# Attention block and mixture of experts: ScalarE and VectorE orders in attention, and expert rows packed in blocks of 128

**Trace summary.** One profiled execution on the slowest core, in us unless ns is written; L12 is line 12 of the kernel. 1 busy time (PEld: TensorE's weight loads), 2 busy tenths in 40 slices (PEclk: granted clock), 3 DMA queues, 4 the chain that ended last, 5 costly groups with the idle time before them and its releaser, 6 DMA issues.

```text
span 1515.3 us, 44266 instructions
## 1 busy us (share of the span) xinstructions
PE 1373.4 (91%) x15839; PEld 1128.0 (74%) x15839; DVE 1080.1 (71%) x2320; ACT 921.0 (61%) x1687; POOL 719.2 (47%) x747
## 2 busy tenths in 40 slices
PE   4789889898989898658899999999999999999996
PEld 2567667676767667512798989989898989998995
DVE  5788989898989899799555555565656565656553
ACT  3677676777777775648455555555555555555553
POOL 3455555545555553300445454545555554545454
PEclk9998999999999998955899999999999999999998
DMA  4234444444444433393233333333323233333332
GB/s 163 85 115 133 125 127 120 126 123 124 127 119 127 123 96 99 118 321 130 48 48 53 50 52 52 52 52 52 51 49 54 49 53 48 54 48 53 51 53 43
DMA packets 101282, 135.15 MB, mean 89 GB/s; under 512 B 19200, under 2 KB 79776, under 8 KB 100064
## 3 DMA queue, kind: packets, MB, share of 16 engines
q1 hardware_dynamic: 73632, 93.44, 20.1%
q0 software_dynamic: 27456, 38.96, 16.2%
HBM read 72.84 MB, written 53.23 MB: 83 GB/s over the span
## 4 chain that ended last, share of the span: by engine, by line
PE 51%; issue 0%; DMA 0%; POOL 0%; ACT 0%; DVE 0%; POOLq 0%
PE pe_h L1355 25%; PE pe_y L1369 25%; PE pe_x L1337 2%; DMA rows_in<-xn_rows,idx_st 0%; POOL out_rows L1273 0%; DVE xe_T L1412 0%; ACT xe_T L1295 0%; ACT y_sb L1306 0%; POOL rows_in L1263 0%; DVE idx_st L1402 0%; POOLq L1272 0%
## 5 line engine op out<-in xcount | busy, mean ns | idle before, releaser
L1355 PE MATMUL pe_h<-xe_T,we_sb 128*128 128x256 f16 x3408 | 419.8, 273 | 1.6 <-DVE xe_T L1412 1.6
L1369 PE MATMUL pe_y<-we_sb,h_hl 128*128 x3408 | 418.1, 273 | 0.0
L1418 DVE TENSOR_TENSOR sq_sb<-r_sb 128x512 f32<-128x512 f32 x284 | 196.0, 690 | 309.0 <-ACT r_sb L1316 309.0
L1355 PEld LDWEIGHTS pe_h<-xe_T,we_sb 128*128 x3408 | 334.1, 98 | 41.3 <-issue 2.0
L1369 PEld LDWEIGHTS pe_y<-we_sb,h_hl 128*128 128x128 f16 x3408 | 333.5, 98 | 37.8
L1263 POOL DMA_INDIRECT rows_in<-xn_rows,idx_st x146 | 147.2, 1008 | 413.0 <-DVE idx_st L1402 335.2
L1273 POOL DMA_INDIRECT out_rows<-y_sb,idx_st x142 | 256.4, 1806 | 46.7 <-issue 43.1
L1316 ACT ACTIVATE r_sb<-pe_h 128x512 f32<-128x512 f32 x284 | 167.8, 591 | 147.5 <-PE pe_h L1355 147.5
L1421 DVE TENSOR_TENSOR h_hl<-sq_sb,h_hl 128x512 f16<-128x512 f32 x284 | 196.7, 693 | 11.0
L1320 ACT ACTIVATE h_hl<-r_sb 128x512 f16<-128x512 f32 x284 | 179.1, 631 | 9.1
L1306 ACT ACTIVATE y_sb<-pe_y,p_st 128x256 f32<-128x256 f32 x142 | 67.2, 474 | 186.7 <-PE pe_y L1369 177.6
(11 more groups left out here) (161 smaller groups left out, 2030.4 us busy)
## 6 DMA issues: line engine op xcount, KB each, us to landing
wp_raw<-in_w SPq DMA_DIRECT2D x64, 256.0 KB, 4.3
w_split<-wp_s SPq DMA_DIRECT2D x64, 256.0 KB, 3.4
we_sb<-w_split SPq DMA_DIRECT2D x8, 2048.0 KB, 15.0
xg<-in_x SPq DMA_DIRECT2D x16, 512.0 KB, 4.4
cg<-in_ctxT SPq DMA_DIRECT2D x16, 512.0 KB, 4.7
out_rows<-x SPq DMA_DIRECT2D x64, 128.0 KB, 2.4
xn_rows<-xn SPq DMA_DIRECT2D x64, 128.0 KB, 1.7
vw<-vw SPq DMA_DIRECT2D x32, 192.0 KB, 2.8
```

The costliest lines, as they stand in the source:

```text
L1355: i = pe.matmul(ps_h[:, c % 2, half * MT:(half + 1) * MT], weights(v, w, ci * F + f * P, P), xT[:, b, a, ci], start=(ci == 0 and w == 0 an ...
L1369: i = pe.matmul(ps_y[:, b, s, 0:D], h_hl[:, c % HR, a, half * MT + s * P:half * MT + (s + 1) * P], weights(v, w, at, D), start=(c == 0 and ...
L1418: dve.tensor_tensor(sq_sb[:, c % 2], r_sb[:, c % 2], r_sb[:, c % 2], ALU.mult).then_inc(sq_done, 1)
```

**Starting point.**

| | before |
|---|---|
| median of 3 runs | 1515.71 us (1513.03 to 1517.64) |
| profiled execution, time | 1517.11 us |
| profiled execution, span | 1515.3 us |
| TensorE busy (PE) | 1373.4 us, 91% |
| VectorE busy (DVE) | 1080.1 us, 71% |
| ScalarE busy (ACT) | 921.0 us, 61% |
| GpSimd busy (POOL) | 719.2 us, 47% |
| double tiles of the expert stage | 71 |

**Task.**

```python
# x, ctx: (64, 128, 256) f32; D = 256, 16 heads, window W = 16
Q, K, V = split(layernorm(x) @ Wq.T + bq), split(ctx @ Wk.T + bk), split(ctx @ Wv.T + bv)
scores = einsum('bhsd,bhswd->bhsw', Q, windows(K)) / sqrt(16)   # 16 positions back, causal
x = x + tanh(g_xattn) * (merge(softmax(scores) * windows(V)) @ Wo.T + bo)

xf = layernorm(x).reshape(8192, 256)
top_logits, top_idx = top_k(xf @ w_g.T, 2)
p = softmax(top_logits)
rank = position of the pair (token, choice) among those of its expert    # choice 0 of all tokens first
valid = rank < 2560                                             # int(1.25 * 8192 * 2 / 8)
buf = zeros(8, 2560, 256).at[top_idx, min(rank, 2559)].add(valid * xf)
h = square(relu(einsum('ecd,edf->ecf', buf, c_fc)))             # f = 1024
y = einsum('ecf,efd->ecd', h, c_proj)
x = x + tanh(g_ffn) * sum(y[top_idx, rank] * p * valid, axis=1)
```

**Modification.** Two things change. In attention, ScalarE makes all four normalized batches of a group one step before the group's transposes (batches 2 and 3 were made at the start of the step of the transposes), and empties the transposes' output before the second norm of an earlier batch instead of behind `weights`; VectorE does the residual, the copy of the logits and the second norm's statistics right behind `take_o` instead of behind the work on q heads and input statistics. In routing and experts, each expert begins at a multiple of 128 rows instead of 256, so that 136 blocks of 128 rows are enough, worked on in 68 double tiles of 256 rows. The two halves of a tile can belong to two experts: each half has a register of its own, and the first layer's matmuls of 256 columns become two of 128 columns.

```diff
-NT = (TOPK * N + E * (MT - 1)) // MT
+NT = ((TOPK * N + E * (P - 1)) // P + SUB - 1) // SUB
...
 # ScalarE, step(k, r) of attention
-                for base in at(r, 0):
-                    norm_out(k, base, (2, 3))
                 if valid(k, r, 1):
                     act.wait_ge(oT_ps, cnt(k, r - 1))
...
+                for base in at(r, -1):
+                    norm_out(k, base, (0, 1))
+                if not at(r, 3):
+                    for base in at(r, 0):
+                        prep(k, base, 0)
                 if valid(k, r, 2):
                     norm2(k, r - 2)
                 for base in at(r, 1):
                     ctx_hi(k, base)
                 if valid(k, r, -2):
                     weights(k, r + 2)
-                for part in (3, 2, 1, 0):
+                for part in (3, 2, 1):
                     for base in at(r, part):
                         prep(k, base, part)
+                if at(r, 3):
+                    for base in at(r, 0):
+                        prep(k, base, 0)
                 for base in at(r, -1):
-                    norm_out(k, base, (0, 1))
+                    norm_out(k, base, (2, 3))
...
 # VectorE, step(k, r) of attention
                 if valid(k, r, 0):
                     take_o(k, r)
+                if valid(k, r, 1):
+                    residual(k, r - 1)
+                if valid(k, r, 3):
+                    keep_logits(k, r - 3)
+                if valid(k, r, 1):
+                    stats2(k, r - 1)
                 for base in before_scores(r, 4):
...
-                if valid(k, r, 1):
-                    residual(k, r - 1)
-                if valid(k, r, 3):
-                    keep_logits(k, r - 3)
-                if valid(k, r, 1):
-                    stats2(k, r - 1)
                 for base in at(r, 1):
                     low_q(k, base)
...
 # routing
-    etab = sb("etab", [P, NT], I32)
+    etab = sb("etab", [P, ST], I32)
...
-        over = sr("over", [P, E, CAP // MT])
+        over = sr("over", [P, E, CAP // P])
...
-        passed, e_of = sr("passed", [P, NT, E]), sr("e_of", [P, NT])
+        passed, e_of = sr("passed", [P, ST, E]), sr("e_of", [P, ST])
...
-            then(dve.scalar_tensor_tensor(out=slot_f[:, :], in0=tbase[:, :], scalar=float(MT), in1=rank[:, :], op0=ALU.mult, op1=ALU.add))
+            then(dve.scalar_tensor_tensor(out=slot_f[:, :], in0=tbase[:, :], scalar=float(P), in1=rank[:, :], op0=ALU.mult, op1=ALU.add))
...
 # experts, TensorE
-                for ci in range(DC):
-                    for w, a in ((0, 0), (0, 1), (1, 0)):
-                        i = pe.matmul(ps_h[:, c % 2, half * MT:(half + 1) * MT], weights(v, w, ci * F + f * P, P), xT[:, b, a, ci],
-                                      start=(ci == 0 and w == 0 and a == 0), stop=(ci == DC - 1 and w == 1))
+                for s in range(SUB):
+                    lo, hi = s * P, (s + 1) * P
+                    for ci in range(DC):
+                        for w, a in ((0, 0), (0, 1), (1, 0)):
+                            i = pe.matmul(ps_h[:, c % 2, half * MT + lo:half * MT + hi], weights(v[s], w, ci * F + f * P, P), xT[:, b, a, ci, lo:hi],
+                                          start=(ci == 0 and w == 0 and a == 0), stop=(ci == DC - 1 and w == 1))
...
-                        i = pe.matmul(ps_y[:, b, s, 0:D], h_hl[:, c % HR, a, half * MT + s * P:half * MT + (s + 1) * P], weights(v, w, at, D),
+                        i = pe.matmul(ps_y[:, b, s, 0:D], h_hl[:, c % HR, a, half * MT + s * P:half * MT + (s + 1) * P], weights(v[s], w, at, D),
...
-        def expert_of(t):
+        def experts_of(t):
 
-            return pe.value_load(etab[0:1, t:t + 1] if isinstance(t, int) else etab[0:1, bass.ds(t, 1)], min_val=0, max_val=E - 1)
+            return [pe.value_load(etab[0:1, SUB * t + s:SUB * t + s + 1], min_val=0, max_val=E - 1) for s in range(SUB)]
```

More of the change, by code:

```diff
@@ L64 @@
 C_CNT = C_PB + ST + SPARE
-C_LT8 = C_CNT + CAP // MT
+C_LT8 = C_CNT + CAP // P
 C_TILE = C_LT8 + E * E
-C_COL = C_TILE + NT
+C_COL = C_TILE + ST
 C_COLR = C_COL + TOPK * B
@@ L1113, in _ @@
             dve.wait_ge(cnt_ps, 1)
-            then(dve.tensor_tensor(over[:, :, :], ps_cnt[:, 0:E].unsqueeze(2).to_broadcast([P, E, CAP // MT]),
-                                   cst[:, C_CNT:C_CNT + CAP // MT].unsqueeze(1).to_broadcast([P, E, CAP // MT]), ALU.is_gt))
+            then(dve.tensor_tensor(over[:, :, :], ps_cnt[:, 0:E].unsqueeze(2).to_broadcast([P, E, CAP // P]),
+                                   cst[:, C_CNT:C_CNT + CAP // P].unsqueeze(1).to_broadcast([P, E, CAP // P]), ALU.is_gt))
             then(dve.tensor_reduce(ntile[:, :], over[:, :, :], AX, ALU.add))
@@ L1163, in _ @@
                     hot(NB * q + j, j)
-            then(dve.tensor_tensor(passed[:, :, :], cst[:, C_TILE:C_TILE + NT].unsqueeze(2).to_broadcast([P, NT, E]),
-                                   last[:, :].unsqueeze(1).to_broadcast([P, NT, E]), ALU.is_ge))
+            then(dve.tensor_tensor(passed[:, :, :], cst[:, C_TILE:C_TILE + ST].unsqueeze(2).to_broadcast([P, ST, E]),
+                                   last[:, :].unsqueeze(1).to_broadcast([P, ST, E]), ALU.is_ge))
             dve.memset(pick[:, ST:ST + SPARE, :], 0.0)
@@ L1392, in _ @@
         for t in range(NT):
-            before, v = v, expert_of(t)
+            before, v = v, experts_of(t)
             run(t, t % 2, v, before)
@@ L1461, in pack_constants @@
     c[:, C_PB:C_PB + ST + SPARE] = N + (np.arange(ST + SPARE)[None] % SUB) * P + p[:, None]
-    c[:, C_CNT:C_CNT + CAP // MT] = np.arange(CAP // MT)[None] * MT
+    c[:, C_CNT:C_CNT + CAP // P] = np.arange(CAP // P)[None] * P
     c[:, C_LT8:C_LT8 + E * E] = (np.arange(E)[:, None] > np.arange(E)[None]).reshape(1, E * E)
-    c[:, C_TILE:C_TILE + NT] = np.arange(NT)[None]
+    c[:, C_TILE:C_TILE + ST] = np.arange(ST)[None]
     c[:, C_COL:C_COL + TOPK * B] = np.arange(TOPK * B)[None] - TOPK * B
```

**Estimate beforehand.** Behind about 726 us the prediction took TensorE to bound the kernel; -33 + 8.5 - 10 + 1 = -33.5 us gave 1482 us, range 1460 to 1520, with faster at 0.77.

**Effect.** The edit cost 14.2% of the run time.

The changed kernel takes 1730.55 us (median of 4 runs, 1730.11 to 1732.11) against 1516.48 us for the kernel before in the same sessions: 1.1417 times the time before, 95% interval 1.1403 to 1.1431, 214 us slower.

A forecast was written before the change was run, and what follows sets the result against it.

The forecast's parts named there:

- Three tiles fewer: Expert stage: 68 double tiles instead of 71, all three on the path that sets the end, -32.9 us.
- matmuls of 128 columns at 56 ns: First expert layer: 96 matmuls per tile at an estimated 56 ns instead of 54.7 ns, +8.5 us.
- TensorE's queue stays ahead: Expert stage: TensorE's queue runs ahead of the array, so no term for its register operations was added.
- The case against it: First expert layer: register operations of 46 ns hold matmuls at 65 ns, +67 us, about 1540 us; slower 0.18.
- The second register load stays hidden: Expert stage: the second register load per tile should cost nothing, since TensorE's queue runs ahead.
- The attention orders: Attention: earlier normalized rows and logits shorten waits of 17.9 and 12.6 us; a third counted, -10 us.
- Larger routing tables: Routing: the larger tables add about 1 us.

**Why the prediction was wrong.**

The forecast was 1482 us, and the kernel took 1730.55. The main cause: TensorE's instruction queue works out weight addresses by register operations, it passes one of them in about 130 ns, and the change doubled them, from 48 to 96 per tile. 96 x 130 ns = 12.5 us, and with about 1.4 us for the two register loads that is 13.9 of the 14.6 us per tile that were measured, more than the 11.0 us that the matmul array needs; the last 0.7 us are not accounted for. Before, 48 x 130 ns = 6.2 us lay hidden behind an array time of 10.95 us.

Three runs show it. With constant weight addresses (the choice of the expert is left out), and all shapes and weight loads kept, the changed kernel took 1490.19 us in place of 1730.55. With the same number of register operations put back, on a register that no matmul of the tiles reads, it took 1733.25 us. With 48 more of them per tile it took 2156.66 us, 423.4 us more, which is 130 ns for each. What the queue does in the time beyond the 46 ns of an operation's record no run shows.

Point by point:

- *Three tiles fewer are worth 33 us, and matmuls of 128 columns at 56 ns take back 8.5 us.* Right where the queue is not the limit: with constant addresses 24 of these matmuls pass in 1.34 us, 55.8 ns each, and 68 tiles with everything else of the change took 1490.19 us, 26 us less than before; these two terms and 1 us for the routing tables make 23.5. No run took the two apart in time. In the changed kernel the matmuls take 70 to 90 ns, held back by the queue.
- *TensorE's queue stays ahead; at worst it holds the first layer's matmuls at 65 ns, and the kernel ends at 1540 us.* This is the step that failed. The sum gave the queue's register operations no time at all. The case against it, taken as the unlikely side, named the mechanism, but priced an operation at the 46 ns of its record, counted those of the first layer alone, and did not work out the 65 ns from anything. The price is the distance from one start to the next, about 130 ns, and the second layer's operations doubled too, from 16 to 32 per tile. Both could be worked out from the trace of the kernel before and the diff: eight operations start within 0.9 us there, about 126 ns apart. 96 of them at 126 ns are 12.1 us per tile before a register load is counted, more than the array's 10.95 us, and with it the sign.
- *The second register load stays hidden.* Only while the queue has room. With constant addresses it cost nothing: no tile waits for the queue. With matmuls of 256 columns in the first layer again (the expert of the second half left out there) and 64 register operations per tile, the kernel took 1501.21 us, and the loads showed as 0.2 to 0.3 us per tile. In the changed kernel TensorE stands idle for 0.94 us at the start of a tile.
- *The attention orders are worth 10 us.* Wrong: alone in the kernel before they changed nothing (1.0002 times the time, interval 0.9993 to 1.0011). The waits of TensorE for normalized rows and for logits did fall, by about 30 us. But VectorE's multiplications for the q heads now stand behind 0.9 us of other work and run into GpSimd's subtractions: 58 of them took 78.6 us in place of 43.8. The 29 that started while a GpSimd subtraction was running took 2.06 us on average, the other 29 at most 0.75 us. TensorE waited 21.3 us for them (3.3 before) and 36.7 us for the low half of the transposed weights of attention (4.3 before). The Trainium skill, "SBUF — State Buffer", section "Who interferes with whom", says that such a multiplication by a scalar can take a port pair that VectorE shares with GpSimd, and that of two such instructions the one that was issued first holds the pair and the other waits. The trace agrees: the second of a pair of multiplications started at 206.85 us, while a subtraction ran from 206.46 to 208.93 us, and ended at 209.48 us, 2.63 us in place of 0.75. No run took the meeting away, so this part is read from traces and not shown by an experiment.
- *Larger routing tables cost 1 us.* Right as far as the traces tell: from VectorE's first routing instruction to the first expert matmul 83.3 us before (642.75 to 726.08) and 84.5 us after (639.37 to 723.89).

So the forecast of a gain stood on a stage in which the array was the limit, and the change took that away.

**What to carry to other kernels.**

Treat an instruction queue as an engine of its own: when a change cuts matmuls into smaller ones or gives them addresses from registers, add up what the queue has to pass per tile, in every layer, and set it against the array's time. Price a queue instruction by the distance between starts in a stretch where the queue runs ahead, not by the length of its record. Where two halves need two registers, the operations that work out addresses double too; one register for both halves (which leaves out the expert of the second half) brought 96 back to 48 per tile, and the time from 1730.55 to 1496.74 us.

**What the runs showed of the hardware.**

- A fused register operation in TensorE's queue has a record of 46 ns and costs the queue 130 ns (423.4 us for 3264 of them), whether one matmul or two stand between it and the next: 24 of them with 24 matmuls took 3.24 us, 16 of them with 24 matmuls 1.96 to 2.14 us where the queue was not ahead.
- A weight address in a register costs nothing beyond its register operation that shows here: with constant addresses and the same register operations the kernel took 1733.25 us, with register addresses 1730.55 us.
- A full 128x128 weight load for each matmul of 128 columns is hidden at full granted clock: 55.8 ns per pair, while a load's own record is 98 ns long.
